# A hybrid block on one core: the front of the scan ordered by chunk, a simpler walk of 39 items, and one gate product moved to GpSimd

**Profile.** The page is one execution under the profiler, slowest core; times in us unless marked ns, Lnnn a source line. Parts: engine busy times, 40 slices in busy tenths (PEclk is TensorE's granted clock), DMA queues, the critical chain, the costliest instruction groups (busy, mean ns, idle before and its releaser), DMA issues.

```text
span 801.8 us, 15035 instructions
## 1 busy us (share of the span) xinstructions
PE 676.2 (84%) x4481; PEld 463.5 (58%) x4493; DVE 558.0 (70%) x1321; ACT 486.0 (61%) x1211; POOL 388.5 (48%) x384
## 2 busy tenths in 40 slices
PE   2797797998988968699999399999999868799993
PEld 2354443544444434488888276666666636588883
DVE  4775799997998974834544678777777738445445
ACT  5655887795996855166554256766666552466550
POOL 4913799686895861436763121122221010737740
PEclk9978799998999999899999589999999979999997
DMA  7700000000000020011112200000000020101105
GB/s 169 236 1 0 1 1 1 0 2 0 1 2 0 0 80 27 24 31 45 50 42 61 72 1 1 2 1 2 2 1 2 1 106 1 53 24 49 53 31 164
DMA packets 24854, 26.88 MB, mean 34 GB/s; under 512 B 5605, under 2 KB 17434, under 8 KB 24778
## 3 DMA queue, kind: packets, MB, share of 16 engines
q1 hardware_dynamic: 20458, 17.29, 7.0%
q0 software_dynamic: 4320, 8.64, 3.7%
HBM read 16.48 MB, written 9.44 MB: 32 GB/s over the span
## 4 chain that ended last, share of the span: by engine, by line
PE 64%; DVE 17%; issue 7%; SPq 4%; ACT 4%; POOL 3%; DMA 0%; ACTq 0%; DVEq 0%; POOLq 0%
PE banks L754 11%; PE banks L1763 10%; PE banks L763 8%; PE banks L1094 6%; SPq L1174 4%; PE banks L1127 3%; DVE conv L1583 3%; PE banks L1754 3%; PE banks L1108 2%; POOL conv L1309 2%; PE banks L1099 2%; PE banks L1707 2%; PE banks L740 2%; DVE X L657 2%; PE banks L690 2%
## 5 line engine op out<-in xcount | busy, mean ns | idle before, releaser
L1309 POOL TENSOR_TENSOR conv<-conv,bcr 128x512 f32<-128x512 f32 x128 | 160.2, 1277 | 51.2 <-DVE conv L1583 49.2
L1583 DVE TENSOR_TENSOR_SCAN conv<-decay,banks 128x512 f32<-128x512 f32 x128 | 149.1, 1201 | 12.1 <-PE banks L1763 7.8
L1763 PE MATMUL banks<-conv,ident 128*128 128x512 f32 x256 | 140.7, 632 | 15.6 <-POOL conv L1309 7.4
L857 ACT ACTIVATE arena<-banks,ngm 128x128 f32<-128x128 f32 (+1 forms) x256 | 86.6, 422 | 72.3 <-DVE ngm L925 72.3
L405 ACT ACTIVATE conv<-banks,arena 128x128 f32<-128x128 f32 x240 | 68.4, 368 | 49.6 <-PE banks L754 48.6
L442 POOL DMA_INDIRECT results<-arena,trow x64 | 65.3, 1021 | 61.0 <-DVE arena L603 48.8
L436 POOL DMA_INDIRECT arena<-rows_x,trow x64 | 64.0, 1000 | 60.5 <-DVE trow L555 41.6
L1408 ACT ACTIVATE decay<-arena,Am 128x510 f32<-128x510 f32 x128 | 84.7, 710 | 0.0
L763 PE MATMUL banks<-we,conv 128*128 x624 | 82.8, 276 | 0.9 <-ACT conv L405 0.9
L1024 POOL TENSOR_SCALAR arena<-arena,own 128x256 f32<-128x256 f32 x28 | 25.3, 921 | 116.6 <-ACT arena L883 116.6
L763 PEld LDWEIGHTS banks<-we,conv 128*128 128x128 f32 x624 | 76.0, 192 | 1.4 <-issue 1.2
(11 more groups left out here) (259 smaller groups left out, 1258.4 us busy)
## 6 DMA issues: line engine op xcount, KB each, us to landing
rows_x<-D SPq DMA_DIRECT2D x16, 256.0 KB, 2.4
arena<-results SPq DMA_DIRECT2D x8, 512.0 KB, 6.6
we<-in_L_ffn_We SPq DMA_DIRECT2D x1, 2048.0 KB
we<-in_L_ffn_We SPq DMA_DIRECT2D x8, 256.0 KB
X<-in_L_attn_a_x SPq DMA_DIRECT2D x4, 256.0 KB, 4.0
arena<-rows_x,trow POOLq DMA_INDIRECT x64, 2.6
results<-arena,trow POOLq DMA_INDIRECT x64
out<-X SPq DMA_DIRECT2D x4, 256.0 KB, 2.3
```

The source lines that it names most:

```text
L857: last = nc.scalar.activation(PR[:, t % 2, j, at:at + kw], score_bank(t, j)[:, at:at + kw], ACT.Exp, bias=ngm[:, t % 2, h, qt, w:w + 1])
L1309: nc.gpsimd.tensor_tensor(hst[:, u, :], hst[:, u, :], Csb[:, i % 2, :], ALU.mult).then_inc(m3_hc, 1)
L1583: nc.vector.tensor_tensor_scan(hst[:, u, :], decay[:, u, :, :].rearrange("p b t -> p (b t)"), src[:], 0.0, ALU.mult, ALU.add).then_inc(m3_ ...
L1763: nc.tensor.matmul(bank[4 + h][:], ident[:], hst[:, u, :], start=(m == 0 and u < 2), stop=(m == NP - 1 and u >= 2)).then_inc(m3_ns, 1)
```

**Old kernel.**

| | us |
|---|---|
| time before, median of 3 (802.97 to 804.88) | 804.64 |
| the profiled execution's own time | 803.6 |
| its span in the profile | 801.8 |
| busy: PE / DVE / ACT / POOL | 676.2 / 558.0 / 486.0 / 388.5 |
| stretch from 0 to 82 us (front of the scan): PE / DVE / ACT / POOL busy | 55.0 / 51.8 / 48.5 / 39.9 |
| stretch from 82 to 287 us (the scan): PE / DVE / ACT / POOL busy | 183.1 / 189.7 / 167.3 / 167.4 |
| stretch from 338 to 434 us (first walk): PE / DVE busy | 90.6 / 46.2 |

**Reference program.**

```python
# scan block: 256 inner channels, 16 states, 4 taps
xz = norm(x) @ W_in.T;  x_part, z = split(xz)
x_conv = silu(causal_depthwise_conv(x_part, conv_w, conv_b))
dt = softplus(x_conv @ W_dt.T + b_dt);  B = x_conv @ W_B.T;  C = x_conv @ W_C.T
h = h * exp(A * dt_t) + x_conv_t * B_t * dt_t;   y_t = sum(h * C_t)
y = (y + x_conv * D) * silu(z);   x + y @ W_out.T
# feed-forward: two of 8 experts for each token, and a shared expert
gates = softmax(relu(x @ Wr1 + br1) @ Wr2 + br2);  tg, ti = top_k(gates, 2);  tg = softmax(tg / 2)
out = silu(x @ Ws1 + bs1) @ Ws2 + bs2
for e in range(8):
    out += sum(tg * (ti == e)) * (silu(x @ We1[e] + be1[e]) @ We2[e] + be2[e])
```

**Patch.**

1. The front of the scan is ordered by chunk. The input projection's weights have a semaphore of their own (`ld_w`), the chunk's norm scaling of chunks 0 and 1 is on DVE, two of the weight copies and the relu of the step size are on ACT, and PE's wait for the feed-forward weights (`LOADED_F`) stands behind the step-size products of three chunks. GpSimd's update of X stands ahead of its rotary products.
2. The gate's second product (`ybuf * zs`) of chunks 0 to 2 is done by GpSimd ahead of later groups' products; chunk 3's stays on DVE.
3. The walk: an item's tile is computed as item minus expert, so one value is loaded per item in place of two; the index work on DVE has fewer operations and part of it stands ahead of `trow`. `shared1(2)`, `shared2(2)` and the additions of chunks 0 to 2 stand ahead of the walk.

```diff
             for r in range(4):
                 slots(r)
-            shared1(2)
+            shared2(2)          # shared1(2) now stands ahead of slots
...
             pe.wait_ge(f["eb"], (k + 1) * RUN["eb"])
-            addresses(0)
-            addresses(1)
+            at_expert[0] = expert_of(pe, 0)
             turn(0)
             turn(1)
             layer1(0)
-            pe.wait_ge(f["x"], 2 + k * RUN["x"])
+            at_expert[1] = expert_of(pe, 1)
+            pe.wait_ge(f["x"], 3 + k * RUN["x"])
             for n in range(NB):
...
+                if n + 2 < NB:
+                    at_expert[n + 2] = expert_of(pe, n + 2)
                 layer2(n)
-                if n + 2 < NB:
-                    addresses(n + 2)
...
-            shared2(2)
             shared2(3)
```

On DVE, between the 32 lane comparisons and the gather's row numbers (`trow`), with `tile_of(e, n)` the columns of tile `n - e`:

```diff
+            add_shared(0)
+            add_shared(1)
+            nc.vector.tensor_copy(coef[:, 0, :], cnt[:]).then_inc(f["g"], 1)
...
+            then(nc.vector.tensor_tensor(endb[:], endb[:], iota[:, 1:NE + 1], ALU.add))
+            then(nc.vector.tensor_tensor(past[:], endb[:].unsqueeze(1).broadcast_to([P, NB, NE]), bcast(iota[:, 0:NB], NE),
+                                         ALU.is_le))
 
             v.wait_ge(f["ic"], (k + 1) * RUN["ic"])
             nc.vector.tensor_scalar(trow[:], bank[6][:, 0:NQ], -1.0, 0.0, ALU.add, ALU.max).then_inc(f["tr_i"], 1)
...
-                at = v.value_load(tb[0:1, n:n + 1], min_val=0, max_val=NQ * P)
-                tile = yall[:, bass.ds(at, C)]
+                tile = yall[:, tile_of(at_expert[n], n)]
...
-            add_shared(0)
-            add_shared(1)
+            add_shared(2)
```

The orders of the front:

```diff
 # PE
+            x_in(0)
+            x_turned(2)
+            x_turned(3)
+            z_in(0)
+            x_in(1)
+            x_in(2)
+            z_in(1)
+            x_in(3)
+            z_in(2)
+            z_in(3)
+            dt_bc(0)
+            dt_bc(1)
...
+            b_turned(0)
+            b_turned(1)
+            dt_bc(2)
             pe.wait_ge(ld_f, LOADED_F)
...
+            dt_bc(3)
 # ACT
+            z_silu(0)
+            x_padded(1)
+            z_silu(1)
+            x_padded(2)
+            x_silu(0)
+            z_silu(2)
+            z_silu(3)
+            x_padded(3)
+            x_silu(1)
+            dt_relu(0)
+            x_silu(2)
+            dt_relu(1)
+            x_silu(3)
+            dt_exp(0)
+            dt_exp(1)
+            dt_relu(2)
+            dt_relu(3)
+            dt_exp(2)
+            dt_exp(3)
 # DVE
+            taps(0)
+            taps(1)
+            dt_folded(0)
+            taps(2)
+            dt_folded(1)
+            taps(3)
+            bc_split(0)
+            bc_split(1)
+            dt_folded(2)
+            dt_folded(3)
+            bc_split(2)
+            bc_split(3)
```

In GpSimd's loop over the scan's groups, behind the four products of a group:

```diff
+                if g and g % NP == 0:
+                    c = g // NP - 1
+                    for h in range(2):
+                        pool.wait_ge(m3_ya, 2 * c + h + 1 + 2)
+                        nc.gpsimd.tensor_tensor(ybuf[:, h, :], ybuf[:, h, :], zs[:, h, cols(c)], ALU.mult)\
+                            .then_inc(m3_y, 1)
```

More of the change, by code:

```diff
@@ L350, in hybrid_block_kernel, with tile_of, tile, expert @@
             *(f"ld{u}" for u in range(UB)), *(f"yl{c}" for c in range(NCH)))}
-        RUN = dict(st=NCH, tr=NCH, xt=NCH, r1=1, r1s=1, lg=1, g=2 * NT + 44, ge=3, ga=3, mk=1, pf=2, nx=4, lo=4, ic=1,
-                   tr_i=1, eb=2, rm=1, xw=32 * NCH, l1=NCH * NI, h=NCH * NI, l2=NCH, x=NCH, yl=16, bt=NQ,
-                   bx=NQ, wc=NB, b1=NB, bh=NB, b2=NB, by=2 * NB, zy=2, so=16 * NQ, dn=2 * NT)
+        RUN = dict(st=NCH, tr=NCH, xt=NCH, r1=1, r1s=1, lg=1, g=2 * NT + 38, ge=3, ga=3, mk=1, pf=2, nx=4, lo=4, ic=1,
+                   tr_i=1, eb=1, rm=1, xw=32 * NCH, l1=NCH * NI, h=NCH * NI, l2=NCH, x=NCH, yl=16, bt=NQ,
+                   bx=NQ, wc=NB, b1=NB, bh=NB, b2=NB, by=2 * NB, zy=1, so=16 * NQ, dn=2 * NT)
+        def tile_of(e, n):
+            return bass.ds(e * P + (NQ - 1 - n) * P, P)
+        def tile(n):
+            return slice((NQ - 1 - n) * P, (NQ - n) * P)
+        def expert(e, at, n):
+            return bass.ds(e * EW + at, n)
+        def expert_of(engine, n):
+            return engine.value_load(eb[0:1, n:n + 1], min_val=max(0, n - NQ + 1), max_val=min(n, NE - 1))
         def landed(k):
@@ L397, in x_out @@
                 a.wait_ge(f["bt"], n + 1 + k * RUN["bt"])
-                nc.scalar.activation(xall[:, n * P:(n + 1) * P], bank[n % 2][:, 0:P], ACT.Copy).then_inc(f["bx"], 1)
+                nc.scalar.activation(xall[:, tile(n)], bank[n % 2][:, 0:P], ACT.Copy).then_inc(f["bx"], 1)
             def hidden(n):
@@ L546, in ffn_vector, with add_shared @@
                     last.then_inc(f["lo"], 1)
[L548 to L552, removed]
+            def add_shared(c):
+                v.wait_ge(f["l2"], c + 1 + k * RUN["l2"])
+                nc.vector.tensor_tensor(X[:, chunk(c), :], bank[4 + c % 2][:].rearrange("p (n c) -> p n c", c=C),
+                                        X[:, chunk(c), :], ALU.add).then_inc(f["x"], 1)
@@ new lines, in ffn_vector @@
+            add_shared(0)
+            add_shared(1)
+            nc.vector.tensor_copy(coef[:, 0, :], cnt[:]).then_inc(f["g"], 1)
+            nc.vector.tensor_copy(coef[:, 1, 0:NE - 1], cnt[:, 1:NE]).then_inc(f["g"], 1)
+            nc.vector.tensor_scalar(endb[:], ends[:, 1, :], 1.0 / P, (1.0 - P) / (2.0 * P), ALU.mult, ALU.add)\
+                .then_inc(f["g"], 1)
+            g[0] += 3
+            v.wait_ge(f["g"], g[0])
+            then(nc.vector.tensor_scalar(endb[:], endb[:], float(3 << 22), None, ALU.add))
@@ L554, in ffn_vector @@
+            then(nc.vector.tensor_scalar(endb[:], endb[:], float(3 << 22), NQ - 1.0, ALU.subtract, ALU.min))
+            then(nc.vector.tensor_tensor(endb[:], endb[:], iota[:, 1:NE + 1], ALU.add))
+            then(nc.vector.tensor_tensor(past[:], endb[:].unsqueeze(1).broadcast_to([P, NB, NE]), bcast(iota[:, 0:NB], NE),
+                                         ALU.is_le))
             v.wait_ge(f["ic"], (k + 1) * RUN["ic"])
             nc.vector.tensor_scalar(trow[:], bank[6][:, 0:NQ], -1.0, 0.0, ALU.add, ALU.max).then_inc(f["tr_i"], 1)
-            then(nc.vector.tensor_tensor(upto, upto, first, ALU.subtract))
@@ L558, in ffn_vector @@
[L558 to L568, removed]
+            nc.vector.tensor_reduce(ebf[:], past[:], AX_X, ALU.add).then_inc(f["g"], 1)
+            nc.vector.tensor_tensor(part3, past[:].unsqueeze(1).broadcast_to([P, 2, NB, NE]),
+                                    coef[:].unsqueeze(2).broadcast_to([P, 2, NB, NE]), ALU.mult).then_inc(f["g"], 1)
@@ L569, in ffn_vector @@
+            v.wait_ge(f["g"], g[0] + 1)
+            nc.vector.tensor_copy(eb[:], ebf[:]).then_inc(f["eb"], 1)
             g[0] += 2
             v.wait_ge(f["g"], g[0])
[L571 to L574, removed]
@@ L583, in ffn_vector @@
-            nc.vector.tensor_copy(tb[:], tbf[:]).then_inc(f["eb"], 1)
-            cols_of, tile_of = {}, {}
+            then(nc.vector.tensor_tensor(tbf[:], iota[:, 0:NB], ebf[:], ALU.subtract))
+            then(nc.vector.tensor_scalar(tbf[:], tbf[:], float(P), None, ALU.mult))
+            then(nc.vector.tensor_reduce(sum3[:], part3, AX_X, ALU.add))
+            at_expert = {}
             def weights(n):
@@ L754, in layer1 @@
                     last = nc.tensor.matmul(bank[2 + n % 2][:, b * P:(b + 1) * P], wst[n % WR][:, b * P:(b + 1) * P],
-                                            xall[:, bass.ds(tile_at[n], P)], start=True, stop=True)
+                                            xall[:, tile_of(at_expert[n], n)], start=True, stop=True)
                 last.then_inc(f["b1"], 1)
@@ L763, in layer2 @@
                     last = nc.tensor.matmul(bank[4 + n % 2][:, 0:C], hbT[:, n % WR, b, :],
-                                            flat[:, bass.ds(expert_at[n] + (W1 + b * C), C)], start=(b == 0), stop=(b == NI - 1))
+                                            flat[:, expert(at_expert[n], W1 + b * C, C)], start=(b == 0), stop=(b == NI - 1))
                 last.then_inc(f["b2"], 1)
@@ L845, in attention_scalar @@
             last.then_inc(f["r0"], 1)
-            ln_root(a, ln_set("lnb", 1))
-            table(ACT.Exp)
             def exps(t, h):
@@ L891, in attention_scalar @@
             x_out(0)
+            ln_root(a, ln_set("lnb", 1))
+            table(ACT.Exp)
             exps(0, 0)
@@ L1258, in _ @@
                                   cmask_f.unsqueeze(1).broadcast_to([P, 512 // P, P])).then_inc(st_const, 1)
+            pool.wait_ge(in_r, 14)
+            pool.wait_ge(m1_st, NCH)
+            for n in range(NT):
+                last = nc.gpsimd.tensor_scalar(X[:, n, :], X[:, n, :], in_s[:, n:n + 1], in_b[:, n:n + 1], ALU.mult, ALU.add)
+            last.then_inc(m3_xu, 1)
             pool.wait_ge(ld_b, LOADED_B)
@@ L1277, in _ @@
                     pool.wait_ge(st_rope, n)
```

(179 more changed lines are left out.)

218 lines of the change are left out of this document (46 added, 172 removed).

**Effect.** Faster: a run takes 3.8% less time than it did.

| | us |
|---|---|
| time after, median of 4 (772.92 to 775.37) | 774.2 |
| time before on the same chip, median of 4 (802.97 to 806.74) | 804.76 |
| ratio after to before, with its 95% interval | 0.9619 [0.9592, 0.9647] |
| the profiled execution's own time, after | 774.6 |
| its span in the profile, after | 772.8 |

The time fell by 30.6 us, more than the 22 that were forecast. First, of the kernel after, its busy times and the two groups of the page that answer to the earlier trace rows. The columns are busy us with the mean ns of one, and the idle time ahead of the group with what ended most of it.

The account below looks back on a forecast made before the run. The prediction saw the front held by the feed-forward weights' load, afterwards by DVE's taps. Front 12, scan 1 and feed-forward layers 9 sum to 22 us, 804.6 to 782.5; 8 times in 10 between 770 and 794.

Parts of the forecast that it names:

- The walk: Feed-forward layers, run twice: 4 to 5 us gained per layer, 9 in all, including the single value load within the walk.
- The feared multiplication: Walk's product addresses: multiplying the expert's number, if PE's sequencer doesn't hide it, adds 39 us, giving 822 us; slower had chance 0.05.
- The walk's start: PE's start of each walk: half the shared products move ahead, row numbers come 2.5 us later, leaving about 1.5 us.
- The end of the layer: End of each feed-forward layer: the results' load lands before the sum can start, so of 3.7 us about 2 count.
- The front: Before the scan: the feed-forward weights' load no longer sets the end; first decay near 67 us from 79.5, 12 less.
- The last tap: In the front, DVE's row of taps, four chunks 22 us with step sizes between: the last ends near 48 us.
- The gate's product: In the scan, DVE loses three pairs of products to GpSimd, which has room: 1 us gained.

**Why the prediction was right in its direction and range, and wrong in its terms.**

The main cause of the 30.6 us is one value load less per item on PE in the two walks. With a second, unused load of the expert's number put back into each item, and all else of the change kept, the kernel took 794.9 us with the loads at the new place and 793.9 us at the old one, against 774.2: 17 to 19 us of the gain are gone by the ratios. With the single load at the old place it took 775.5 us. With the two loads of the kernel before moved to the new place, and nothing else changed, it took 800.7 us, half a per cent less than the kernel before. It is the number of loads, then, and hardly their place. The other 11 to 13 us are less sure: they are spread over the front, the starts of the walks and the attention, and only the attention's part was put back in a run of its own.

- **The walk was the term that failed.** The forecast took 4 to 5 us per feed-forward layer, about 1 of it from within the walk. Measured: 8.0 and 8.7 us from within the walks alone. A load is 472 ns of PE's sequencer, and an item's instructions leave room for one but not for two: the item's period fell from 2.41 to 1.89 us, about the price of one load. The first items show the same from the other side: where a shared product stands behind the second layer, four items in each walk, the period is 2.76 to 2.83 us before and 2.76 after. With some 0.86 us more of PE's work in an item, two loads cost next to nothing. The kernel before names the cause in the view of the line of the walk's transposes, by the idle time ahead of them (us, times):

```profile
its engine sat idle before it (us, times) until:
  issue: 35.6, 65
```

  The view adds two kinds of idle time: 24.6 us ahead of the transposes' weight loads, and 11.0 ahead of the transposes themselves, of which 8.3 are the starts of the two walks. So the 35.6 us are not the price of the loads. But nothing that the profile shows was awaited at the line behind the two loads, again and again: the sequencer was late.
- **The walk did not give all that the period promised.** 39 items by 0.52 us would be 20 us per walk. In the first walk of the two kernels, from each item's second layer to the next, the fifteen items behind those with a shared product took 1.90 us on average in place of 2.33, the nine behind them 2.52 in place of 2.37, and the last nine 1.76 in place of 2.15. What held up the nine in the middle is in the same view of the kernel after:

```profile
its engine sat idle before it (us, times) until:
  DMA arena<-rows_x,trow: 22.5, 33
  DVE X L562: 3.6, 4
  issue: 1.9, 8
```

  The transposes now wait for gathers: 9.4 of the 22.5 us are their own idle time (3.2 of it at the starts of the walks), the rest that of their weight loads in the same waits. GpSimd issues a scatter and a gather in turn for each tile, as its timeline and PE's show late in the first walk:

```profile
389.45 0.97 POOL L449 DMA_INDIRECT arena<-rows_x,trow  x1 [0.30 <-issue]
...
390.73 1.02 POOL L455 DMA_INDIRECT results<-arena,trow  x1 [0.30 <-DVE arena L606]
...
392.05 0.97 POOL L449 DMA_INDIRECT arena<-rows_x,trow  x1 [0.30 <-issue]
392.14 0.33 PE L743 MATMUL banks<-ident,arena 128*128 128x128 f32 x1 [0.40 <-DMA arena<-rows_x,trow]
```

  From gather to gather it is 2.60 us, longer than the item's 1.89, so the walk eats up the gathers that were issued ahead and then goes at GpSimd's pace.
- **The feared multiplication cost next to nothing.** The strongest way to the other side was that PE's sequencer would pay for a multiplication in every product's address, taken at 0.5 us for each item; no run shows such a price. Both programs have one register instruction ahead of the first layer (median 47 ns before, 60 after) and one ahead of each product of the second layer (46 and 51 ns); the price lay in the loads, and there it fell.
- **The walk's start was about right.** Forecast: 1.5 us per layer, with the gather's row numbers 2.5 us later. Measured, from the scan's end and from the attention's end to the first transpose: 2.9 and 1.7 us, with the row numbers 1.8 and 2.3 us later. The first transpose now waits for the first gather (1.57 us in the first walk), and the next ones wait too: up to the first product of the second layer the gain is 1.6 and 0.8 us.
- **The end of the layer gave nothing.** Forecast: about 2 us per layer, as the results' load would land before the sum can start. Measured: 0.3 and 0.1 us. After the change the load is issued at 421.61 us and the first sum waits for it until 426.44, 4.8 us. Before, it was issued at 436.6 us, landed at 441.5 by the trace, and the sum began at 441.72, right behind the shared products: the load was ahead of the sum, as the forecast had it, but by 0.2 us only. Two paths of nearly the same length ended there before, and shortening one left the other.
- **The front gave half.** Forecast: first decay at 67 us, from 79.5. That was the second decay, the one in the chain of waits; the first began at 78.9. Measured: 72.8, 6.1 us less in place of 12. That the weights' load would no longer bind was right. The last tap was put at 48 us and ended at 52.6 (48.55 + 4.06), because DVE waits for ACT's answers longer than allowed for, once 6.7 us ahead of the first step size; the 20 us behind the tap were right. This stage also differs between executions: over six profiled executions with the new front the first decay came at 72.0 to 76.1 us (mean 73.7), over two with the old one at 75.7 and 78.9 (mean 77.3). By the means the front gave 3.6 us. Its share is therefore rough, and was not isolated by a run of its own.
- **The gate's product gave nothing.** Forecast: 1 us. With the product back on DVE the kernel took 775.4 us (ratio 0.9625 against 0.9619, each within 0.003). In the traces the scan takes 208.2 to 209.9 us in five kernels with the product on GpSimd, and 207.9 in three with it on DVE. DVE gained only idle time: at the first seam between chunks it stood still for 1.57 us ahead of the next scan.
- **A term was missing.** The change also moves the second part of the norm ahead of the attention (its root and its closing) and the exponential's table load behind the attention's first work. Neither the list of changes nor the prediction has it. With this put back alone the kernel took 778.1 us, 3.9 us more by the ratios (0.9667 against 0.9619), with intervals that just touch. The attention's first input came 9.8 us behind the first weighted sum in place of 5.9; in the whole attention the traces show 0.7 to 4.0 us, 3.4 between the two kernels compared here.

So the total lay in the range by luck: terms that were too high (front, end of the layer, gate) met terms that were too low or missing (walk, attention).

**What to carry to other kernels.**

Where PE shows "issue" as the cause of its idle time at one line, time after time, count the sequencer's own instructions ahead of that line: a value loaded into a register cost 472 ns here. With one per item PE's products followed each other without a gap, with two they did not. Before taking out the last piece of work on the path's end, look at what else ends within a microsecond of it; and before speeding up a loop, compare its new period with the period of every engine that feeds it, here GpSimd's 2.60 us for a gather and a scatter.

**What the runs showed of the hardware.**

The value load's price and its effect were not expected: 472 ns on the sequencer, invisible in PE's busy time, and worth 17 to 19 us in 78 items. A gap moves with the loads: 0.29 us of issue ahead of the second layer when two stand there, and at the seam between items when they stand behind it.

ACT's table loads stand between exponential and logarithm in both directions: 1.28 us each, in the front of the kernel after.

```profile
64.40 1.28 ACT L1418 ACT_TABLE_LOAD   x1
65.69 5.01 ACT L1418 ACTIVATE arena<-arena,one_t 128x512 f32<-128x512 f32 x8
70.72 1.28 ACT L1422 ACT_TABLE_LOAD   x1
```

The Trainium skill, "ScalarE: Activation LUTs", section "Table sets: the hidden batching unit", names a set that holds both functions and counts one load for a logarithm followed by an exponential. This trace differs: the loads ahead of the logarithms and behind them are two. As this kernel was built, the measurement decides.
